# A decoder layer on eight cores: the output weight in a tile of its own, loaded early, with new engine orders

**Profile.** One profiled execution on the slowest core, in us unless ns is written; L12 is line 12 of the kernel. 1 busy time (PEld: TensorE's weight loads), 2 busy tenths in 40 slices (PEclk: granted clock), 3 DMA queues, 4 the chain that ended last, 5 costly groups with the idle time before them and its releaser, 6 DMA issues.

```text
span 179.5 us, 3317 instructions; the slowest of 8 cores (175.3 to 179.5 us)
## 1 busy us (share of the span) xinstructions
PE 161.1 (90%) x1094; PEld 116.1 (65%) x1094; DVE 136.6 (76%) x306; ACT 111.5 (62%) x173; POOL 83.2 (46%) x146
## 2 busy tenths in 40 slices
PE   7499999999789999999989992979999998899990
PEld 5278566867656677777557652765656567778880
DVE  0388387998545999898929982976999888988853
ACT  2013599874793685538957972576899993754320
POOL 8324213667567598792321650142225495458000
PEclk9969999999999999999999999696999999999999
DMA  3999304846109956200982534130020000000112
GB/s 70 277 279 189 108 0 91 128 91 115 50 0 155 138 63 122 54 15 8 156 132 72 121 118 118 25 106 0 2 73 0 0 5 0 0 2 0 62 71 105
DMA packets 14025, 13.99 MB, mean 78 GB/s; under 512 B 1400, under 2 KB 13240, under 8 KB 14008
## 3 DMA queue, kind: packets, MB, share of 16 engines
q1 hardware_dynamic: 14008, 13.78, 36.4%
HBM read 6.24 MB, written 1.05 MB: 41 GB/s over the span
## 4 chain that ended last, share of the span: by engine, by line
PE 58%; ACT 13%; DVE 7%; DMA 7%; issue 6%; POOL 6%; SPq 2%; DVEq 0%; ACTq 0%; POOLq 0%
PE banks L583 13%; PE banks L621 8%; ACT probs L1107 6%; PE banks L575 6%; PE banks L737 6%; PE banks L697 5%; DMA spec<-in_wo 4%; PE banks L603 4%; PE banks L558 3%; PE banks L720 3%; DMA spec<-in_attn_w 3%; PE banks L784 2%; PE banks L566 2%; PE banks L748 2%; PE banks L636 2%
## 5 line engine op out<-in xcount | busy, mean ns | idle before, releaser
L1407 DVE TENSOR_REDUCE neg_max<-banks 128x4 f32<-128x1024 f32 x32 | 37.7, 1216 | 5.9 <-PE banks L697 5.9
L1107 ACT ACTIVATE probs<-banks 128x1024 f32<-128x1024 f32 x32 | 31.1, 1033 | 3.7 <-PE banks L720 3.3
L737 PE MATMUL banks<-probs,v_sb 128*32 128x256 f32 x256 | 17.7, 404 | 0.4 <-ACT probs L1107 0.2
L720 PE MATMUL banks<-q_stack,k_stack 51*128 51x256 f32 x128 | 14.9, 321 | 1.8 <-ACT probs L1107 1.6
L697 PE MATMUL banks<-k_stack,q_stack 48*128 48x256 f32 x128 | 14.0, 326 | 1.0 <-issue 0.8
L621 PE MATMUL banks<-wf,hT 128*128 128x512 f32 x32 | 14.7, 592 | 0.0
L720 PEld LDWEIGHTS banks<-q_stack,k_stack 51*128 51x128 f32 x128 | 9.7, 190 | 7.4 <-ACT probs L1107 3.1
L697 PEld LDWEIGHTS banks<-k_stack,q_stack 48*128 48x128 f32 x128 | 10.0, 205 | 5.8 <-issue 3.5
L592 PE MATMUL banks<-still 128*128 128x256 bf16 x66 | 12.6, 346 | 1.0 <-DVE still L1314 1.0
L737 PEld LDWEIGHTS banks<-probs,v_sb 128*32 128x32 f32 x256 | 7.3, 114 | 6.5 <-issue 1.6
L1787 POOL TENSOR_TENSOR kv_odd<-kv_odd,eps_sb 128x2 f32<-128x2 f32 x12 | 3.5, 296 | 17.2 <-DVE kv_odd L1437 17.1
(11 more groups left out here) (175 smaller groups left out, 398.9 us busy)
## 6 DMA issues: line engine op xcount, KB each, us to landing
k_stack<-k_parts SPq DMA_DIRECT2D x24, 128.0 KB, 4.1
q_stack<-q_parts SPq DMA_DIRECT2D x24, 128.0 KB, 4.0
x_sb<-in_x SPq DMA_DIRECT2D x4, 256.0 KB, 8.0
cT<-in_ctx SPq DMA_DIRECT2D x4, 256.0 KB, 6.2
out_rows<-x_sb SPq DMA_DIRECT2D x4, 256.0 KB, 2.1
spec<-in_attn_w SPq DMA_DIRECT2D x3, 256.0 KB, 7.0
mag<-in_rows SPq DMA_DIRECT2D x1, 384.0 KB, 6.2
sq<-in_dft SPq DMA_DIRECT2D x1, 256.0 KB, 3.8
```

Source lines behind the costliest of these rows:

```text
L720: last = pe.matmul(to[:, 512 * c + s * S:512 * c + (s + 1) * S], k_stack[here, b % R, j, s * P:(s + 1) * P], q_stack[here, b % R, j], star ...
L737: last = pe.matmul(to[2 * DH * j:2 * DH * (j + 1), (g % 2) * S:(g % 2 + 1) * S], v_sb[:, b % R, s, h], probs[:, h % 8, s], start=(s == 0), ...
L1107: act.activation(probs[:, 2 * (j % 4):2 * (j % 4) + 2].rearrange("p h s n -> p (h s n)"), pairs[T_PAIR[b][j]][:], ACT.Exp, scale=SOFTMAX_S ...
L1407: v.tensor_reduce(neg_max[:, b % R, :, 2 * j:2 * j + 2].rearrange("p s c -> p c s"), pairs[N_PAIR[b][j]][:].rearrange("p (c s n) -> p c s ...
```

**Starting point.**

- time, median of 3: 182.23 us (181.71 to 183.20)
- profiled execution: 181.42 us, span of its slowest core 179.5 us
- spans of the 8 cores: 175.3 to 179.5 us
- mean granted TensorE clock of the cores: 0.962 to 0.981
- TensorE busy: 161.1 us (90%)
- VectorE busy: 136.6 us (76%)
- ScalarE busy: 111.5 us (62%)
- GpSimd busy: 83.2 us (46%)
- DMA: 13.99 MB

**Computes.**

```python
# 1: attention by spectra
q, k, v = (unit(ln(x) @ W.T + b) for W, b in (...))   # unit: FFT, divide by magnitude, inverse FFT
s = cumsum(ifft(fft(k) * fft(v)), axis=1)
x = x + ifft(fft(s) * conj(fft(q))).real
# 2: cross attention, 16 heads of 16 columns
Q = ln(x) @ Wq + bq;  K = ctx @ Wk + bk;  V = K @ Wv + bv
O = Q + softmax(Q K.T / 4) V                           # by head
O = layernorm(O) * g0 + b0
O = O + gelu(O @ Wo + bo)
x = x + layernorm(O) * g1 + b1
# 3: token mix
h = ln(x);  prev = h shifted down by one row
r = sigmoid((mu_r*h + (1-mu_r)*prev) @ W_r.T)
k = (mu_k*h + (1-mu_k)*prev) @ W_k.T
x = x + r * (square(relu(k)) @ W_v.T)
```

**Change tried.** Four tiles are new, and nothing lies over another tile there any more: the output weight, four rows, the factors and the small statistics. The rows' two loads become one. The load of the output weight and its rows has no wait, and is issued after the keys of batch 1; the factors are set early. The zero edge of `h3T` keeps a shorter wait. Besides, x of batch 0 is loaded first, every engine's list has a new order, some steps change engine, and the banks are drawn anew. The warming products are 26 + 7 before fold 1 and 33 later in the old list, 26 + 21 before fold 0 and 46 later in the new one.

```diff
+        wo_sb = sb("wo_sb", [P, DC, D])
+        ffn_rows = sb("ffn_rows", [P, 4, D])
+        factors = sb("factors", [P, DC, P])
+        small_sb = sb("small_sb", [P, 96])
...
-        wo_sb, wr_sb, wkf_sb = (cut(spec_flat, i * DC * D, DC, D) for i in range(3))
+        wr_sb, wkf_sb = (cut(spec_flat, i * DC * D, DC, D) for i in range(2))
-        wo_added = mag_flat[:, DC * D:(DC + 1) * D]
-        ffn_rows = cut(mag2[:].rearrange("p s i n -> p (s i n)"), 0, 3, D)
-        g0_row, b0_row, g1 = (ffn_rows[:, i] for i in range(3))
+        g0_row, b0_row, g1, wo_added = (ffn_rows[:, i] for i in range(4))
-        factors = cut(flat(g_odd[:]), 0, DC, P)
-        small = flat(kv_odd[:])
+        small = small_sb[:]
...
+        def spectra_free(eng):
+            eng.wait_ge(x1b_done, B)
...
             def load_ffn(i):
                 if i == 0:
+                    sp.dma_start(ffn_rows[:], rows[2:6].partition_broadcast(P)).then_inc(wo_in, 16)
+                else:
                     tiles_free(sp)
-                    sp.dma_start(wo_added, rows[5].partition_broadcast(P)).then_inc(wo_in, 16)
-                    sp.dma_start(ffn_rows, rows[2:5].partition_broadcast(P)).then_inc(wo_in, 16)
-                load((wo_sb, wkf_sb, wr_sb, wvf_sb)[i], (wo, wk_t, wr_t, wv_t)[i], wo_in if i == 0 else ffn_in)
+                load((wo_sb[:], wkf_sb, wr_sb, wvf_sb)[i], (wo, wk_t, wr_t, wv_t)[i], wo_in if i == 0 else ffn_in)
...
+            load_x(0)
             load_consts()
             load_dft()
             load_aw(0)
-            load_x(0)
...
             stack_k_lo(1)
+            load_ffn(0)
             stack_q_hi(0)
...
-            load_ffn(0)
             stack_q_lo(3)
             stack_m(2)
             load_ffn(1)
             load_ffn(2)
+            load_ffn(3)
             stack_m(3)
-            load_ffn(3)
...
             keep_warm(26, 0)
+            turn_h(0)
+            keep_warm(21, 6)
             fold(0)
-            keep_warm(7, 0)
             fold(1)
-            turn_h(0)
             fold(2)
...
+            sum_wo()
+            attend(1, 1)
             exp_scores(1, 4)
...
             exp_scores(1, 7)
-            attend(1, 2)
-            sum_wo()
             turn_on(0)
...
+            def wo_factors():
+                v.wait_ge(consts_in, 48)
                 v.tensor_tensor(b0_left, b0, g0, ALU.subtract).then_inc(factors_set, 1)
...
             set_zeros()
-            row_sums_of(0)
             x_stats(0)
             x_moments(0)
+            h_norm(v, 0)
+            row_sums_of(0)
             row_sums_of(1)
-            h_norm(v, 0)
```

More of the change, by code:

```diff
@@ L43 @@
 BANK = {
[L44 to L65, removed]
+    "fold": (0, 4, 2),
+    "turn_h": (5, 7, 6, 3),
+    "spec_q": (5, 5, 7, 6),
+    "cumsum": (2, 6, 3, 2),
+    "turn_g": (1, 3, 7, 7),
+    "inverse": (4, 5, 0, 6),
+    "turn_h2": (1, 4, 2, 3),
+    "proj_q": (6, 4, 3, 3),
+    "turn_q": (5, 0, 0, 4),
+    "proj_k": (3, 4, 4, 4),
+    "proj_v": (1, 5, 5, 4),
+    "turn_m": (4, 6, 4, 2),
+    "sum_wo": (4,),
+    "turn_on": (5, 0, 7, 7),
+    "proj_o": (5, 7, 1, 4),
+    "turn_h3": (1, 5, 0, 5),
+    "ffn_k": (6, 1, 2, 0),
+    "ffn_r": (0, 2, 3, 4),
+    "ffn_v": (1, 1, 5, 1),
+    "spec_kv": ((0, 4), (4, 0), (6, 5), (1, 0)),
+    "turn_o": ((2, 2), (5, 3), (3, 1), (0, 0)),
+    "attend": ((7, 2), (5, 2), (2, 2), (1, 6)),
 }
 N_PAIR = (
[4 rows of a table removed]
[4 rows of a table added]
 )
 T_PAIR = (
[4 rows of a table removed]
[4 rows of a table added]
 )
@@ L388, in scale_on @@
         def scale_on(eng, b):
-            need(eng, wo_in, 48 if b == 0 else 0)
+            need(eng, wo_in, 32 if b == 0 else 0)
             need(eng, o2_done, b)
@@ L408, in difference @@
             need(eng, xr_done, b)
-            need(eng, factors_set, 1 if b == 0 else 0)
+            need(eng, edges_set, 1 if b == 0 else 0)
             eng.wait_ge(h3T_done, b + 1)
@@ L497, in _ @@
             load_aw(0)
-            load_x(0)
             load_aw(1)
             load_aw(2)
-            load_x(2)
[L502 to L510, removed]
+            load_x(1)
+            load_raw(0)
+            load_rows()
+            load_raw(1)
+            load_x(3)
+            load_raw(2)
+            load_c(0)
+            load_x(2)
             stack_k_hi(0)
             stack_k_lo(0)
-            load_c(3)
+            load_raw(3)
+            load_c(1)
             load_c(2)
@@ L520, in _ @@
             stack_k_lo(2)
+            load_c(3)
             stack_q_hi(1)
@@ L815, in _ @@
             cumsum(0)
-            keep_warm(3, 4)
+            keep_warm(3, 0)
             proj_k(1)
-            proj_v(0)
             spec_kv(2, 0)
+            spec_kv(2, 1)
             turn_g(0)
-            spec_kv(2, 1)
+            spec_q(2)
             inverse(0)
-            spec_q(2)
+            cumsum(1)
+            keep_warm(3, 2)
             turn_h(3)
-            cumsum(1)
-            keep_warm(3, 7)
+            proj_v(1)
             proj_k(2)
+            keep_warm(5, 2)
             turn_h2(0)
-            proj_v(1)
+            turn_g(1)
             proj_q(0)
-            turn_g(1)
+            inverse(1)
+            cumsum(2)
+            keep_warm(3, 2)
             spec_kv(3, 0)
-            inverse(1)
             spec_kv(3, 1)
             spec_q(3)
-            cumsum(2)
-            keep_warm(3, 2)
+            turn_q(0)
+            turn_g(2)
             turn_h2(1)
-            turn_q(0)
             max_scores(0, 0)
             max_scores(0, 1)
+            max_scores(0, 2)
             proj_q(1)
-            max_scores(0, 2)
             max_scores(0, 3)
+            inverse(2)
+            keep_warm(3, 1)
             max_scores(0, 4)
-            keep_warm(3, 2)
-            turn_g(2)
             max_scores(0, 5)
-            turn_q(1)
[L850 to L856, removed]
+            max_scores(0, 6)
+            proj_k(3)
+            proj_v(2)
+            turn_h2(2)
+            max_scores(0, 7)
+            turn_q(1)
+            proj_q(2)
             max_scores(1, 0)
@@ L859, in _ @@
             turn_m(0)
-            turn_h2(2)
-            keep_warm(3, 7)
+            cumsum(3)
+            keep_warm(3, 5)
             max_scores(1, 2)
-            proj_q(2)
+            turn_q(2)
+            max_scores(1, 3)
+            keep_warm(3, 5)
+            max_scores(1, 4)
+            max_scores(1, 5)
+            keep_warm(3, 5)
+            exp_scores(0, 0)
+            exp_scores(0, 1)
             turn_g(3)
-            max_scores(1, 3)
-            max_scores(1, 4)
-            exp_scores(0, 0)
+            exp_scores(0, 2)
@@ L868, in _ @@
+            max_scores(1, 6)
+            max_scores(1, 7)
             inverse(3)
-            exp_scores(0, 1)
-            exp_scores(0, 2)
-            max_scores(1, 5)
             exp_scores(0, 3)
+            exp_scores(0, 4)
             attend(0, 0)
-            exp_scores(0, 4)
-            max_scores(1, 6)
+            max_scores(2, 0)
             exp_scores(0, 5)
             attend(0, 1)
-            max_scores(1, 7)
+            max_scores(2, 1)
+            max_scores(2, 2)
+            turn_m(1)
@@ L879, in _ @@
+            turn_h2(3)
+            turn_o(0, 0)
             exp_scores(0, 6)
             exp_scores(0, 7)
-            turn_h2(3)
-            turn_o(0, 0)
+            proj_q(3)
             attend(0, 2)
+            exp_scores(1, 0)
+            max_scores(2, 3)
             attend(0, 3)
[L885 to L891, removed]
+            exp_scores(1, 1)
@@ L917, in _ @@
+            attend(1, 2)
             attend(1, 3)
-            proj_o(0)
+            exp_scores(2, 0)
+            max_scores(3, 4)
+            exp_scores(2, 1)
             turn_o(1, 1)
[L920 to L923, removed]
+            max_scores(3, 5)
             exp_scores(2, 2)
-            max_scores(3, 5)
+            max_scores(3, 6)
+            keep_warm(4, 2)
             exp_scores(2, 3)
             attend(2, 0)
-            max_scores(3, 6)
+            max_scores(3, 7)
@@ L946, in _ @@
             exp_scores(3, 3)
-            keep_warm(3, 7)
+            keep_warm(3, 0)
+            exp_scores(3, 4)
             attend(3, 0)
-            exp_scores(3, 4)
-            turn_h3(0)
[L951 to L955, removed]
+            keep_warm(3, 0)
+            attend(3, 1)
+            exp_scores(3, 5)
+            exp_scores(3, 6)
+            exp_scores(3, 7)
+            turn_h3(0)
             turn_o(3, 0)
+            turn_on(2)
             attend(3, 2)
             attend(3, 3)
-            turn_on(2)
+            keep_warm(5, 3)
             turn_o(3, 1)
             proj_o(2)
+            ffn_k(0)
+            ffn_r(0)
             turn_h3(1)
-            ffn_r(0)
-            ffn_k(0)
             turn_on(3)
-            keep_warm(5, 4)
+            ffn_v(0)
             proj_o(3)
-            ffn_v(0)
             ffn_k(1)
+            keep_warm(5, 7)
```

(220 more changed lines are left out.)

121 lines of the change are left out of this document (57 added, 64 removed), and 16 rows, old and new, of tables (N_PAIR, T_PAIR).

**After the run.** The kernel now needs 6.2% more time.

The kernel after takes 193.17 us (median of 4, 192.59 to 194.28) against 182.71 us (181.71 to 183.27) before: ratio 1.0625, 95% interval 1.053 to 1.072, 11.4 us longer by that ratio. Two more executions of the kernel after took 193.42 and 194.79 us. The ratios in this text leave out executions in which one die was slower than the other at a lower clock, so they are not quotients of the medians beside them (1.057 here). I had predicted 178.5 us.

What follows compares the result with a forecast made beforehand. TensorE was taken to bound the kernel up to about 90 us, with a serial tail from 160 us. 182.2 - 3.5 - 1.7 - 0.5 + 1.4 = 177.9 us, plus 0.6 put back: 178.5 us, range 175.0 to 181.5.

Steps and rivals of the forecast that it cites:

- the clock's term in the sum: Before fold 0, 21 new warming products may keep up the clock, which was 0.64 and cost 1.1 of the fold's 2.98 us.
- the start: Ahead of and between the folds: x loaded first, transpose and warming products moved or added; gain 0.5 us, give or take 0.8.
- The prediction's strongest way to the slower side: New orders stop TensorE or the exponentials twice for 2 to 3 us, clock falls behind: 184 us; slower by over 1%, 0.12.
- the wait of 3.5 us: The matrix product summing the output weight waits 3.5 us for its late load; with own tiles this goes wholly.
- 1.7 us of low clock behind it: After the output weight's stop, clock 0.73 for 5 us and 0.93 for the next 5; this 1.7 us was expected to go.
- The 1.4 us for more warming products later: Later, 46 warming products instead of 33: the 13 more add 1.4 us where TensorE is the bound.
- the margin: 0.6 us put back because some freed time will meet ScalarE's exponentials, in the chain from 120 us.

**Why the prediction was wrong.**

**What the outcome is made of.** The main cause of 193 us is that TensorE's granted clock fell to 0.81 at 17 to 19 us and did not recover before 177 us on four cores of the profiled execution; in each of the six executions first measured at least two cores had a mean clock of 0.83 to 0.84. I call an execution with at least two cores below 0.88 limited. In one and the same execution the cores with a full clock took 171.8 us and the limited ones 189.5 us, 17.7 us more; 16 products in a row took 4.2 us instead of 3.46. The kernel before, with spans up to 179.5 us and a mean clock of 0.96 to 0.98 in its profile, was at its usual 182 to 183 us beside it. Executions of the new kernel that were not limited took 174.5 to 177.7 us, 0.963 (0.950 to 0.975) of before on one chip and 0.972 (0.967 to 0.977) on another.

**The step that failed** is the clock's term in the sum. The prediction said that warming products ahead of the first fold "may keep the clock up", and counted 0.5 us of gain for the start; it took for granted that an engine kept busy gets the full clock. The trace of before shows falls to the half clock behind idle time only, so nothing in it contradicted this. The runs show a second kind of fall, to 0.81, which comes while the engine is busy (8.89 of 8.90 us) and on several cores at once. Its price of 17.7 us is larger than every term in the sum. The prediction's strongest way to the slower side (orders that stop an engine for 2 to 3 us twice, 184 us) was another one, and it did not happen: no wait of TensorE in the new kernel's profile is longer than 1.6 us.

**What brings the fall to 0.81** is shown in part. It is not a trait of the lost pause: with the output weight in its own tile and loaded early, and nothing else changed, the old kernel took 179.1 us and none of 4 executions was limited. It begins at the start: in each profile that shows it, it came at 17 to 24 us, 6.5 to 9 us after the first fold where that ran at a full clock. And the start is enough for it. On one chip the old kernel with the new start alone (x of batch 0 first, its transpose ahead of the folds, 21 more warming products, nothing between the three folds) had it at the same moment as the new kernel, for 15 us on half of the cores, while the mean clock of the unchanged old kernel on these cores, 0.971, leaves little room for it: it was 0.970 and 0.968 on two other chips.

Why it then holds is less clear. In two series the kernel after was limited in 9 of 11 executions and the one before in none of 11. With TensorE's old first steps in the new kernel it was 0 of 4 where the unchanged one had 3 of 5. Without the 21 products it was 1 of 4, on a chip where the kernel before had 1 of 7 and the kernel before with these products 1 of 5. On the chip with the brief falls no kernel was limited, 0 of 6 for the new one. That the start raises the odds fits all of this, but the numbers are small and the chips differ. Which of its parts does it, and why the clock comes back after 4 to 15 us on one chip and only at the end, 159 us later, on another, stay open. (The Trainium skill, "TensorE: Matmul & The Clock Gate", Part 1, describes a limiter that takes a die's clock to 13/16, and says that it goes by current and that operands of zeros don't trip it. The warming products multiply zeros; no run here changed their data.)

**The output weight.** Predicted: the wait of 3.5 us and 1.7 us of low clock behind it go, 5.2 us together. With that part alone the old kernel became 2.8 us faster (1.7 to 3.9). Both terms did go: the core that waited 3.5 us has no idle time before the sum, and its clock behind it was 1.00 and 0.96 instead of 0.73 and 0.93. From the last product ahead of the sum to the end it took 68.3 us instead of 73.0, 4.7 less. What the sum lacked is that the cores reached that product later, this one by 1.4 us and all in the mean by 1.2; whether the early load costs that, or the other chip, is not shown. A second fall of the clock, on five of eight cores between 118 and 125 us (behind waits for ScalarE's exponentials on the core that was read), was there before and stayed. In the new kernel it is gone: the stretch from 117 to 126 us has 1.00 on a core without the limit. That came with the rest of the change, as the new weight alone does not do it.

**The start.** Predicted 0.5 us of gain, give or take 0.8. The whole new start on the old lists gained 1.1 us (ratio 0.994, 0.988 to 0.999), on the chip where it also brought 4 to 15 us at 0.81. The warming products are its larger part: without the 21 the new kernel took 178.6 us where it took 176.1 with them, on the same chip, 2.5 us; in the old kernel the same products gave 2.7 us (ratio 0.985, 0.977 to 0.994). Without them the clock was 0.81 in the mean from 9.1 to 18 us, half for 3 of these microseconds, and with them 1.00. So the mechanism was as named, but the products are worth more than the whole term.

**The rest.** The 1.4 us for more warming products later was not isolated, nor were the orders. The sum knew nothing of the 0.81; its 177.9 us before the margin lie a little above the 174.5 to 177.7 us of the executions that were not limited. That is near in part by luck: the weight alone brought 2.8 us instead of 5.2 and the start 1.1 instead of 0.5, and the rest of the 5.1 to 6.8 us that the new kernel gains when not limited is left for the orders, which no run took alone.

**What to carry to other kernels.**

Look at the granted clock core by core before anything else: a level between half and full on a busy engine, on some cores and not on others, means that more than the program's own stalls is measured, and the full-clock cores of the same execution show what the change itself did. Here keeping TensorE busy ahead of the first real work gained 2.5 to 2.7 us, and the kernel that did so lost 17.7 us in some executions to a lower clock that came or didn't from one execution and one chip to the next, so time such a change on several chips and count how often it is limited. When a long wait is taken away, compare the times at which the work ahead of it and behind it starts: the wait and the low clock behind it can both go, and the kernel still gain less than their sum (2.8 us of 5.2 here).

**What the runs showed of the hardware.**

The granted clock has a third value, 0.81, beside 0.5 and 1.0. It came while TensorE was busy (3.00 of 3.00 us from 14 to 17 us on each core that then fell), not behind idle time. It took cores in groups: 0 to 3 alike and 4 to 7 alike in some executions, but also cores 4 and 5 with 6 and 7 free (0.83 against 0.99), or 6 and 7 with 4 and 5 free (0.84 against 1.00). Cores beside them with the same program kept 1.00, one of them busy 6.00 of 6.00 us from 14 to 20 us. It held to the end of the work in one profile (159 us) and for 4 to 15 us in those of another chip, with the same program. All four cores at 0.81 had a wait of 1.4 us near 90 us; on one of them it was followed by 0.5 for 7 us, and then by 0.81 again. And the mean clock of a stretch can be 0.81 for another reason, as a mix of 0.5 and 1.0: only finer stretches tell the two apart.
